# A two-layer image block on one core: the expert stage gates raw rows, and ScalarE's affine moves ahead of the layer norm's factor

## The diff under test

In softmax_apply GpSimd instead of ScalarE scales the small matrix; VectorE's add also sums its output, which replaces its bn_stats; GpSimd turns the sum into a mean and ScalarE squares the centered chunk and sums that. The group norm's factors are then formed from these sums.

In the expert stage the rows that are copied by DMA and gated are the raw ones (`xst`, now four buffers), not centered and not scaled. The token's factor is multiplied into a second set of gates on GpSimd, and the centering matrix into the expert weights once (`CEN` x `WE`). The scaling on VectorE, the transposes back on TensorE and the copy `xs` on ScalarE are gone. The bias takes two bf16 matmuls (`ebp`, `ebq`) in place of one. The gates of VectorE's tiles go through three PSUM banks instead of two, and its tiles 0 to 2 are multiplied one step earlier. ScalarE's order in a step is: gate copy, square, copy of the turned chunk, gate copy, copy of the turned gates, four affines, then the factor (Ln, Exp).

```diff
+            def step(k, u):
+                i, two, _, _ = chunk(k, u, 2)
+                if live(i):
+                    if after(i, 2):
+                        pool.wait_ge(s.z, i - 1)
+                    nc.gpsimd.tensor_tensor(zw[two], m.work[:, cols(pair_of(k, u, 2)[0], P)],
+                                            r.fq[:, cols(i, 1)].to_broadcast([P, P]), ALU.mult).then_inc(s.zw, 1)
+                i, _, _, _ = chunk(k, u, 0)
+                if live(i):
+                    pool.wait_ge(s.y, i + 1)
+                    nc.gpsimd.tensor_tensor(r.nmean[:, cols(i, 1)], total[:, cols(i, 1)], part, ALU.mult).then_inc(s.mean, 1)
...
+                i, two, _, _ = chunk(k, u, 0)
+                dve.wait_ge(s.z, i + 1)
+                nc.vector.scalar_tensor_tensor(m.Y[:, cols(i)], zP[two][:, :], 1.0, m.Y[:, cols(i)], ALU.mult, ALU.add,
+                                               accum_out=total[:, cols(i, 1)]).then_inc(s.y, 1)
...
+                act.wait_ge(s.mean, i + 1)
+                if after(i, 2):
+                    act.wait_ge(s.sq, i - 1)
+                nc.scalar.activation(sqP[two][:, :], m.Y[:, cols(i)], ACT.Square, bias=r.nmean[:, cols(i, 1)],
+                                     accum_out=r.m2[:, cols(i, 1)]).then_inc(s.sq, 1)
...
+            link(dve, nc.vector.tensor_reduce(means, by_pair(r.nmean), AX.X, ALU.add))
+            link(dve, nc.vector.tensor_scalar(means, means, -1.0 / PER, None, ALU.mult))
+            link(dve, nc.vector.tensor_tensor(by_pair(sq), by_pair(r.nmean), spread(means, PER), ALU.add))
+            link(dve, nc.vector.tensor_tensor(sq, sq, sq, ALU.mult))
+            link(dve, nc.vector.scalar_tensor_tensor(sq, r.m2, 1.0 / CH, sq, ALU.mult, ALU.add))
+            link(dve, nc.vector.tensor_reduce(v, by_pair(sq), AX.X, ALU.add))
...
                 weigh(k, u, ND)
-                weigh(k, u, ND + 1)
-                i, two, _, half = chunk(k, u, 7)
+                i, two, four, half = chunk(k, u, 7)
                 if live(i):
                     pool.wait_ge(s.te, i + 1)
                     pool.wait_ge((s.xin0, s.xin1)[two], 16 * (half + 1))
-                    nc.gpsimd.tensor_tensor(xst[two], xst[two], xin[two], ALU.add).then_inc(s.xa, 1)
-                i, _, _, pair = chunk(k, u, 4)
+                    nc.gpsimd.tensor_tensor(xst[four], xst[four], xin[two], ALU.add).then_inc(s.xa, 1)
+                weigh(k, u, ND + 1)
...
+                    nc.gpsimd.tensor_tensor(
+                        gates[:, n:3 * n].rearrange("p (c g e) -> p c g e", c=2, e=E),
+                        e3(gate).unsqueeze(1).to_broadcast([P, 2, G, E]),
+                        rec.unsqueeze(1).unsqueeze(3).to_broadcast([P, 2, G, E]), ALU.mult).then_inc(s.g, 1)
                     pool.wait_ge(s.g, SPLITS * pair + 3)
+                    nc.gpsimd.tensor_tensor(e3(gates[:, 0:n]), e3(gates[:, n:2 * n]), spread(factor, E),
+                                            ALU.mult).then_inc(s.g, 1)
+                    pool.wait_ge(s.g, SPLITS * pair + 4)
                     if after(i, 2):
                         pool.wait_ge(s.gtp, 2 * pair)
-                    nc.gpsimd.tensor_tensor(part(0, 3), copies(gate, 3), zeros(3), ALU.add).then_inc(s.g, 1)
-                    pool.wait_ge(s.g, SPLITS * pair + 4)
-                    nc.gpsimd.tensor_tensor(f3(r1), f3(gate), part(0, 1)[:, :, 0, :], ALU.subtract).then_inc(s.g, 1)
-                    nc.gpsimd.tensor_tensor(part(1, 3), copies(gate, 3), part(0, 3), ALU.subtract).then_inc(s.g, 1)
-                    pool.wait_ge(s.g, SPLITS * pair + 6)
-                    nc.gpsimd.tensor_tensor(part(2, 2), copies(r1, 2), part(1, 2), ALU.subtract).then_inc(s.g, 1)
+                    nc.gpsimd.tensor_tensor(part(0, 3), copies(gates, 3), zeros(3), ALU.add).then_inc(s.g, 1)
+                    pool.wait_ge(s.g, SPLITS * pair + 5)
+                    nc.gpsimd.tensor_tensor(copies(rest, 2), copies(gates, 2), part(0, 2), ALU.subtract).then_inc(s.g, 1)
+                    nc.gpsimd.tensor_tensor(part(1, 3), copies(gates, 3), part(0, 3), ALU.subtract).then_inc(s.g, 1)
+                    pool.wait_ge(s.g, SPLITS * pair + 7)
...
             def step(k, u):
                 gates_out(k, u, ND)
-                i, two, _, _ = chunk(k, u, 5)
-                if live(i):
...
+                i, two, _, _ = chunk(k, u, 6)
+                if live(i):
+                    norm.square(act, i)
+                i, two, four, pair = chunk(k, u, 7)
+                if live(i):
+                    act.wait_ge(s.gn, i + 1)
+                    if after(i, SIDES):
+                        act.wait_ge(s.cen, i - SIDES + 1)
+                        act.wait_ge((s.xb0, s.xb1)[two], 16 * (pair - 1))
+                        act.wait_ge(*dup_done(k, u, 7 - SIDES))
+                    nc.scalar.copy(xst[four], turnP[:, :]).then_inc(s.te, 1)
+                gates_out(k, u, ND + 1)
+                i, two, _, _ = chunk(k, u, 2)
+                if live(i):
+                    act.wait_ge(s.gtp, i + 1)
                     if after(i, 2):
-                        act.wait_ge(*dup_done(k, u, 3))
-                    nc.scalar.copy(xs[two], turnP[:, :]).then_inc(s.xs, 1)
-                gates_out(k, u, ND + 1)
+                        act.wait_ge(s.mo, NU // 2 * (i - 1))
+                    nc.scalar.copy(gT[two], gtP[:, :]).then_inc(s.gt, 1)
+                affine(k, u, 0)
+                affine(k, u, 1)
...
+                if live(i):
+                    norm.rstd(act, i, two, four, (s.g, SPLITS * (pair - 2) + 4))
...
+                    if q >= 3 or after(i, 1):
+                        pe.wait_ge(s.xgd, ND * i + q - 2)
+                    nc.tensor.matmul(gbD[q % 3][:, :], sel[:, q * P:(q + 1) * P], gT[two], start=True,
...
-                i, two, _, _ = chunk(k, u, 5)
-                if live(i):
-                    pe.wait_ge(s.norm, i + 1)
-                    if isinstance(i, int) and i + 1 < NCH:
-                        pe.wait_ge(s.te, i + 2)
-                    elif not isinstance(i, int):
-                        pe.wait_ge(s.te, i + 2)
-                    for t in range(T):
-                        mm = nc.tensor.transpose(turnP[:, t * P:(t + 1) * P], side.xT[two][:, t * P:(t + 1) * P], m.w("I"))
-                    mm.then_inc(s.xsp, 1)
-                gates_dve(k, u, 1, 2)
+                gates_dve(k, u, 1, 3)
+                i, _, four, _ = chunk(k, u, 6)
+                if live(i):
+                    pe.wait_ge(s.xa, i + 1)
+                    norm.center(pe, i, xst[four])
                 gates_pool(k, u, 1, ND + 1)
...
-                    norm.center(pe, i, xst[two])
-                gates_dve(k, u, 1, 3)
                 i, two, _, _ = chunk(k, u, 7)
                 if live(i):
...
+                    pe.wait_ge(s.t, 4 * (i + 1))
+                    if after(i, 6):
+                        pe.wait_ge(s.gt, i - 5)
+                    elif i >= 1:
...
+                gates_dve(k, u, 1, 4)
+                gates_dve(k, u, 1, 5)
                 i, two, _, _ = chunk(k, u, 1)
...
                     nc.tensor.matmul(moP[:, :], ebp, gT[two], start=True, stop=False, skip_group_check=True)
+                    nc.tensor.matmul(moP[:, :], ebq, gT[two], start=False, stop=False, skip_group_check=True)
...
+                    if not isinstance(i, int):
+                        pe.wait_ge(s.te, i + 6)
+                    else:
+                        pe.wait_ge(s.te, min(i + 6, NCH))
...
                 multiply(k, u, 0)
-                gates_dve(k, u, 1, 4)
-                gates_dve(k, u, 1, 5)
                 multiply(k, u, 1)
                 gates_dve(k, u, 2, 0)
                 gates_dve(k, u, 2, 1)
+                gates_dve(k, u, 2, 2)
+                gates_pool(k, u, 2, ND)
                 multiply(k, u, 2)
-                gates_pool(k, u, 2, ND)
                 multiply(k, u, 3)
...
+            nc.tensor.matmul(m.PS[2][:, 256:256 + 2 * E], m.w("CEN"), mw("RW"), start=True, stop=True)
+            nc.tensor.matmul(m.PS[2][:, 0:256], m.w("CEN"), mw("WE"), start=True, stop=True).then_inc(s.fold, 1)
...
-                weigh(k, u, 0)
-                route(k, u, 0)
-                weigh(k, u, 1)
-                route(k, u, 1)
...
                     nc.vector.tensor_tensor(m.X[:, cols(i)], m.X[:, cols(i)], moP[:, :], ALU.add).then_inc(s.x2, 1)
+                route(k, u, 0)
+                weigh(k, u, 1, 3)
+                route(k, u, 1)
                 route(k, u, 2)
-                weigh(k, u, 2)
+                weigh(k, u, 1, 4)
+                i, two, _, _ = chunk(k, u, 6)
+                if live(i):
+                    norm.sums(dve, i, two)
+                weigh(k, u, 1, 5)
                 route(k, u, 3)
-                weigh(k, u, 3)
                 route(k, u, 4)
-                i, two, _, _ = chunk(k, u, 6)
-                if live(i):
-                    norm.sums(dve, i, two)
```

(181 more changed lines are left out.)

60 lines of the change are left out of this document (19 added, 41 removed).

## The program it belongs to

```python
# x: (8, 64, 64, 64) float32, taken as 8 x 4096 tokens of 64 channels
x = x + conv0(ln_c(x))   # Q, K, V 1x1; softmax over tokens; xs + Q @ (K^T V); then GroupNorm(8), weight, bias
t = tokens(x)
t = t + ffn0(ln_t(t))    # the expert stage:
#   n = (t - mean) / sqrt(var + 1e-5) over the 64 channels of a token
#   probs = softmax(n @ router_w + router_b), 8 experts; the top 2, renormalised: g1, g2
#   out = g1 * (n @ expert_w[e1] + expert_b[e1]) + g2 * (n @ expert_w[e2] + expert_b[e2])
x = image(t)
x = x + conv1(ln_c(x))   # 1x1 q, k, v, linear attention of 8 heads, 1x1
t = tokens(x)
t = t + ffn1(ln_t(t))    # linear, batch norm, y = sigmoid(Wx + y @ V^T) along the tokens
```

## Where the time went without the edit

| what | value |
|---|---|
| measured time, median of 3 | 850.93 us |
| the profiled execution, its time and its span | 851.57 us, 849.7 us |
| TensorE busy / VectorE / ScalarE / GpSimd, whole span | 731.1 / 683.4 / 505.9 / 414.1 us |
| mean granted clock of TensorE | 0.928 |
| the same four in the 60 us from 300 to 360 us (expert stage) | 58.13 / 52.83 / 47.67 / 39.63 us, granted clock 1.00 |
| the same four in the 10 us from 180 to 190 us (softmax_apply) | 9.37 / 10.00 / 3.05 / 0.00 us, granted clock 1.00 |
| the same four in the 50 us from 190 to 240 us (factors, start of the expert stage) | 22.04 / 21.32 / 31.16 / 11.84 us, granted clock 0.62 |

### One profiled run, no edit

One profiled execution on the slowest core, in us unless ns is written; L12 is line 12 of the kernel. 1 busy time (PEld: TensorE's weight loads), 2 busy tenths in 40 slices (PEclk: granted clock), 3 DMA queues, 4 the chain that ended last, 5 costly groups with the idle time before them and its releaser, 6 DMA issues. The chain is left out here.

```text
span 849.7 us, 17837 instructions
## 1 busy us (share of the span) xinstructions
PE 731.1 (86%) x4266; PEld 410.9 (48%) x4266; DVE 683.4 (80%) x1937; ACT 505.9 (60%) x1116; POOL 414.1 (49%) x823
## 2 busy tenths in 40 slices
PE   6999994883489999999999997899996899986980
PEld 3666663222444334334334322677773455545870
DVE  4999996794358888989898875677775699987998
ACT  2666662234777787887787621366663255555990
POOL 3555550001256656666656662566551366660380
PEclk9999997895669999999999999799997899998995
DMA  4222110002344444444444320221210344430009
GB/s 140 72 67 74 62 38 1 1 0 99 113 125 111 115 123 111 113 123 111 112 123 109 88 51 25 88 76 74 76 61 1 141 171 173 176 133 0 1 24 373
DMA packets 40672, 78.00 MB, mean 92 GB/s; under 512 B 5424, under 2 KB 5552, under 8 KB 40496
## 3 DMA queue, kind: packets, MB, share of 16 engines
q1 hardware_dynamic: 40624, 77.46, 29.0%
HBM read 18.71 MB, written 16.78 MB: 42 GB/s over the span
## 5 line engine op out<-in xcount | busy, mean ns | idle before, releaser
L999 DVE TENSOR_TENSOR YA<-PS,YA 128x512 f32<-128x512 f32 x192 | 129.0, 675 | 13.1 <-PE PS L896 12.0
L916 PE MATMUL PS<-YA 128*64 128x512 f32 x512 | 138.4, 619 | 0.2 <-DVE YA L999 0.2
L791 POOL TENSOR_TENSOR YA<-YA 128x512 f32<-128x512 f32 x64 | 81.8, 1299 | 88.9 <-ACT YA L832 88.3
L874 ACT ACTIVATE YA<-YA,small 64x256 f32 (+1 forms) x128 | 106.9, 835 | 4.1 <-issue 1.5
L317 POOL TENSOR_TENSOR YA<-YA 128x512 f32<-128x512 f32 x64 | 66.8, 1044 | 58.6 <-DVE YA L304 31.1
L271 DVE BATCH_NORM_STATS2 YA<-PS 128x6 f32<-128x64 f32 x512 | 73.2, 216 | 25.4 <-PE PS L263 25.4
L800 POOL TENSOR_TENSOR YA<-YA 128x512 f32<-128x512 f32 x32 | 40.8, 1275 | 98.0 <-ACT YA L853 97.1
L896 PE MATMUL PS<-YA 128*128 128x512 bf16 x192 | 68.9, 389 | 9.0 <-DVE YA L999 7.6
L414 PE MATMUL PS<-YA,W 128*128 128x512 f32 (+1 forms) x128 | 67.2, 607 | 0.0
L308 ACT ACTIVATE YA<-YA,W 128x8 f32<-128x8 f32 x64 | 19.3, 301 | 73.2 <-POOL YA L291 73.2
L832 ACT COPY YA<-PS 128x512 f32<-128x512 f32 x64 | 37.5, 585 | 38.0 <-PE PS L916 35.3
(11 more groups left out here) (199 smaller groups left out, 1790.3 us busy)
## 6 DMA issues: line engine op xcount, KB each, us to landing
X<-YA SPq DMA_DIRECT2D x64, 256.0 KB, 2.3
YA<-YA SPq DMA_DIRECT2D x128, 128.0 KB, 2.4
X<-x_dram SPq DMA_DIRECT2D x32, 256.0 KB, 2.8
YA<-x_dram SPq DMA_DIRECT2D x32, 256.0 KB, 2.8
YA<-X SPq DMA_DIRECT2D x32, 256.0 KB, 2.3
x_scratch<-YA SPq DMA_DIRECT2D x32, 256.0 KB, 2.2
out_dram<-X SPq DMA_DIRECT2D x16, 512.0 KB, 5.0
W<-wpk_dram SPq DMA_DIRECT2D x1, 1032.0 KB, 6.3
```

The lines of the kernel that those rows point to most:

```text
L791: nc.gpsimd.tensor_tensor(xg[q], xg[q], dup[four][q % 2], ALU.mult).then_inc(s.xgp, 1)
L874: ins = nc.scalar.activation(tst[two][odd * C:(odd + 1) * C, :].rearrange("p (r h c) -> p c r h", h=2, c=C)[:, :, :, h], Yr[q, cols(a, C), ...
L916: mm = nc.tensor.matmul(moP[h * C:(h + 1) * C, :], mw("WE")[:, e * C:(e + 1) * C], xg[2 * e + h], start=False, stop=(e == E // 2 - 1), ski ...
L999: nc.vector.tensor_tensor(xg[q], gbP[q % 2][:, :], dup[four][q % 2], ALU.mult).then_inc(s.xgd, 1)
```

## Timing with the edit

Change in run time: +1.9%.

The changed kernel takes 867.22 us (median of 4, 865.76 to 868.51) against 850.68 us: ratio 1.0192, 95% interval 1.0176 to 1.0207. It is 16.5 us slower.

What follows compares the result with a forecast made beforehand. TensorE's order, waits included, set the old expert step; a ring through ScalarE was to hold the new one. From 850.9 us, minus 18 (expert steps), minus 4 (softmax_apply), plus 2 (preparation and last square) gave 831 us, range 819 to 846.

Steps and rivals of the forecast that it cites:

- The ring through ScalarE: Expert stage: a chain through ScalarE from center to next center would hold the new step at 8.1 to 8.3 us.
- 0.55 us shorter: Expert stage: gain expected per step against 8.77 us before, giving 18 us over 32 steps.
- the factor, the logits and the handovers: Expert step: remaining links up to the next center, estimated at 1.1 us.
- The long instructions: Expert step: center 1.34 us, a square and three copies at 0.59, four affines at 0.84, making 7.05 us.
- 0.43 us a step from the wait for the scaling: Expert stage: TensorE loses its wait ahead of the transposes, 12.9 us for 30 chunks or 0.43 us a step.
- 0.72 us a step from four transposes: Expert stage: TensorE loses four transposes, 21.5 us for 30 chunks or 0.72 us a step.
- the net 0.76 of the sum: Expert step: TensorE loses 0.72 us transposes and 0.43 us wait, gains a 0.39 us bias matmul; net 0.76 us.
- 4 us from softmax_apply: softmax_apply: VectorE loses 21.9 us of bn_stats, but with TensorE's floor close under it only 4 us gained, an estimate.
- 2 us lost to a longer preparation: Longer weight preparation and the longer wait for the last square give back about 2 us of softmax_apply's gain.
- VectorE loses its scaling: Expert step: VectorE no longer does its scaling; no separate size was given.
- The way to the other side: Expert stage: affines ahead of the factor make the ScalarE chain longer than 8.8 us, 855 us; slower given 0.09.

## Looking back

### Why the prediction was wrong

The forecast was 831 us and faster, the outcome 867.22 us and slower than 850.68.

**The main cause** is ScalarE's order in the expert stage. The change put four affines (the group norm's scale and shift of a chunk, 3.4 us together) ahead of a 0.22 us Exp, the exponential of the gap to the second expert, on which VectorE's gate sum waits in every second step. VectorE stood idle for 28.1 us in 14 steps there, and behind that wait come, in order, its three multiplies, the logits, TensorE's center and ScalarE's next square. With the Exp alone put ahead of the affines the kernel took 845.23 us, 22.0 us less; with the layer norm's factor put ahead as well, 833.37 us. So the two places together cost 33.9 us, the rest of the change gains 850.8 - 833.4 = 17.4 us, and the net is the 16.5 us measured. They do not simply add: with the factor alone put ahead the kernel took 871.23 us, 4 us more. In the kernel before, moving the same Exp behind the affines cost 78 us (930.56 against 852.26).

**The ring through ScalarE, put at 8.1 to 8.3 us.** This is the step that failed. The forecast had a step of the expert stage held by the chain center, square, copies, affines, logits and the next center, and so 0.55 us shorter than the 8.77 us before; it came out 0.42 us longer, at 9.19 us. The ring was the right object. But I summed its long instructions and left out the small Exp, and I set 1.1 us for "the factor, the logits and the handovers" without laying VectorE's order beside it. In the trace after, one turn from the start of the affines to the next start goes from 349.59 to 359.54 us, 9.95 us: 3.4 us affines, 2.6 us from their end over Exp, sum, reciprocal and three multiplies (1.89 us) to the start of the logits, 0.4 us to the center, 3.6 us through center, square, three copies and the waits between them. The long instructions, put at 7.05 us, took 7.0; the rest, put at 1.1 us, took 3.0 (1.9 in the short step before it), and that is the term that was wrong. The Exp's new place could be read from the code. In the trace before it started at 302.03 us and its sum at 304.99, 2.7 us of slack with two copies and the square still behind it; in the changed kernel with both instructions ahead of the affines it has 1.7 us (346.95 to 348.63), and 3.4 us of affines more than use that up.

**0.43 us a step from the wait for the scaling.** TensorE's transposes back waited for VectorE's scaling, and both went out. Mis-sized: of the 12.9 us that TensorE waited there, 12.8 lay between 200 and 262 us, while the pipeline filled, as the view of the waits in that window shows for the kernel before:

```profile
PE PS L929 <- DVE YA L228: 12.8, 4, 3.2
```

A steady step of the kernel before had nothing of it to give back. I divided a total by 30 where the profile could have been asked by window.

**0.72 us a step from four transposes.** TensorE did lose them, and its busy share fell, but it was not what held the step: with the order repaired the steady step went from 9.12 to 8.73 us, 0.39 us and not the net 0.76 of the sum. I had taken TensorE's 58.13 of 60 us as proof that its order set the pace. The Trainium skill, Perfetto Trace Analysis, section Identifying the Most-Contended Engine, says that TensorE's matmul busy share is no good measure of how near it is to its limit. By that the trace agrees: the work taken out (0.72 us of transposes less 0.39 us of bias matmul) is 0.33 us a step, which would leave 8.79 us if TensorE had been at its limit at 9.12, and with VectorE's logits put ahead of three multiplies as well, the same TensorE work ran in steady steps of 8.33 us. How full TensorE was with the order repaired (54.88 us of 60) is not exact, since that window has five matmuls fewer than weight loads on record.

**4 us from softmax_apply.** This was to come from taking bn_stats (21.9 us) off VectorE. Nothing came: 37.3 us from VectorE's first to last start, before and after. VectorE had been busy without a gap, but TensorE's matmuls, 36.7 us then and 37.0 now, fill the same 37.3 us, 1.20 us a chunk, so the two limits lay together, and VectorE, relieved, waited 18.9 us for TensorE.

**2 us lost to a longer preparation.** It did not show where it was expected: the first affine of the expert stage starts at 198.1 us in both kernels. The first add is 5.2 us later all the same, from the waits while the pipeline fills, the factor's place above all: with the Exp ahead, putting the factor ahead too brought the first add from 256.7 to 247.4 us.

**VectorE loses its scaling.** It did, 0.68 us a step, yet with the order repaired its busy time per step is 57.05 / 60 x 8.73 = 8.30 us against 52.83 / 60 x 9.12 = 8.03 before. Some of its small routing operations took longer, 3.5 us a step for all of them in place of 3.0 in the steady stretch; the next section but one shows one. The rest of the difference was not traced.

**The way to the other side,** given 0.09, was a ring longer than 8.8 us, at 855 us. Ring and sign came true; the reasons I gave, gate copies that wait for the last multiply and late GpSimd tiles, are not what the waits from 300 to 480 us show (1.2 us and 2.6 us in the changed kernel, against 17.3 us of VectorE for the Exp), and the price was 12 us too low. A range of 819 to 846 us rested on a ring that I had not walked instruction by instruction.

### What to carry to other kernels

When instructions move within an in-order engine, list every small instruction that now stands behind a long block, and how much slack its reader had in the old trace: here a 0.22 us Exp with 1.7 us of slack directly ahead of 3.4 us of affines went behind them and cost 22 us in all. Walk a ring through every engine's order, also through what stands ahead of its links (here three multiplies ahead of the logits, worth 9.8 us). Before a wait is spread over the steps, ask in which window it lies.

### What the runs showed that I had not expected

A VectorE operation of two SBUF inputs is drawn out beside a GpSimd operation. The same instruction is in both timelines, in the changed kernel first:

```profile
341.85 1.31 POOL L812 TENSOR_TENSOR YA<-YA 128x512 f32<-128x512 f32 x1
...
343.35 0.29 DVE L1053 SCALAR_TENSOR_TENSOR work<-work 128x128 f32<-128x128 f32 x1
```

and in the kernel with both the Exp and the factor put ahead of the affines:

```profile
339.51 1.32 POOL L812 TENSOR_TENSOR YA<-YA 128x512 f32<-128x512 f32 x1
339.73 1.25 DVE L1053 SCALAR_TENSOR_TENSOR work<-work 128x128 f32<-128x128 f32 x1
```

It takes 0.29 us alone and 1.25 us when it starts 0.2 us after a GpSimd multiply, and it ends 0.15 us after that. The Trainium skill, SBUF — State Buffer, section SBUF: two separate sides, calls the port pair that the two engines share an exclusive lock: of a VectorE operation with two SBUF inputs and a GpSimd operation that reads SBUF, the one that starts first has it for the whole instruction and the other is blocked. By that rule the trace agrees. So VectorE's busy share contains waits, and moves with the phase of GpSimd's work.

Moving the factor alone ahead of the affines, which makes it earlier for its reader, made the kernel 4 us slower (871.23 us), because it pushed the Exp back.

TensorE's granted clock was lower where TensorE stood idle more: in the 60 us from 300 us it was 1.00 (the 2.4 GHz level) in the kernel before, 0.97 in the changed kernel, in which TensorE was busy 52.60 us of 60, 0.94 with the factor alone ahead, at 50.13 us busy, and 1.00 again with both instructions ahead, at 54.88 us busy. So part of what the Exp's place costs may be the lower clock that follows from its waits; the two were not separated.
